# Sixteen-head linear attention: the small attention matmuls go in pairs between the single matmuls of the dense groups

## What was changed

The bunches of 8 or 16 small matmuls between the dense groups are gone. Each dense group now takes a function `small(G, kc)` and calls it after each of its 8 matmuls; it places one pair of small matmuls there, or none. The product with v goes into fill 0, that with the state into fill 1, the scores of the next chunk into fills 2 and 3 (four pairs each), the state's update into fill 4. VectorE's masks, ScalarE's evacuation of the state and the semaphores move to match. The matmuls themselves, and their number, stay. The first chunk's scores stay in bunches.

The core of the diff (`gate` and `up` are changed as `projection` is; the semaphore of a dense group is raised at its last matmul as before):

```
-            def projection(T, idx):
+            def projection(T, idx, small=None, G=0):
...
                     for kc in range(DC):
                         ins = e.matmul(ps[:, b, :], wqk[:, oc // 2, kc, (oc % 2) * P:(oc % 2 + 1) * P],
                                        x_fm[:, T % 2, kc, :], start=(kc == 0), stop=(kc == DC - 1))
+                        if kc == DC - 1:
+                            ins.then_inc(sem["proj"], 1)
+                        if small:
+                            small(G, kc)
...
-            def scores(G, half):
+            def scores(G, pair):
+                T, c, half, q = G // 4, G % 4, pair // 4, pair % 4
...
+                if q == 0 and 2 * G + half > 0:
                     e.wait_ge(sem["mask"], 2 * G + half)
-                for h in range(8 * half, 8 * half + 8):
...
+                for r in range(2):
+                    ins = e.matmul(ps[:, SC + r, q * P:(q + 1) * P],
+                                   qk[T % 2][64 * r:64 * r + 64, 8 + pair, c * P:(c + 1) * P],
+                                   qk[T % 2][64 * r:64 * r + 64, pair, c * P:(c + 1) * P],
                                    start=(q == 0), stop=(q == 3), skip_group_check=True)
-                ins.then_inc(sem["sc"], 1)
-
-            def attend(G):
+                if q == 3:
+                    ins.then_inc(sem["sc"], 1)
+
+            def next_scores(G, kc):
+                if G + 1 < CHUNKS and kc < 4:
+                    scores(G + 1, kc)
+
+            def more_scores(G, kc):
+                if G + 1 < CHUNKS and 2 <= kc < 6:
+                    scores(G + 1, kc + 2)
+
+            def intra(G, pair):
...
+                for r in range(2):
+                    h = 2 * pair + r
+                    ins = e.matmul(ps[64 * r:64 * r + 64, YO + pair // 4, (pair % 4) * P:(pair % 4 + 1) * P],
                                    v[T % 2][:, c, h * 64:(h + 1) * 64], at_sb[:, G % 2, at_slot(h), :],
                                    start=(pair % 4 == 0), stop=(g == 0), skip_group_check=True)
...
+            def cross(G, pair):
...
+                for r in range(2):
+                    ins = e.matmul(ps[64 * r:64 * r + 64, YO + pair // 4, (pair % 4) * P:(pair % 4 + 1) * P],
+                                   S_sb[64 * r:64 * r + 64, pair * 64:(pair + 1) * 64],
+                                   qk[T % 2][64 * r:64 * r + 64, pair, c * P:(c + 1) * P],
+                                   start=False, stop=True, skip_group_check=True)
...
-            def update_state(G):
+            def state(G, pair):
...
+                for r in range(2):
+                    h = 2 * pair + r
+                    ins = e.matmul(ps[64 * r:64 * r + 64, ST, pair * 64:(pair + 1) * 64],
                                    k_tm[:, G % 2, h * 64:(h + 1) * 64], v[T % 2][:, c, h * 64:(h + 1) * 64],
                                    start=False, stop=(g == 14), skip_group_check=True)
...
             for G in range(CHUNKS):
-                more = G + 1 < CHUNKS
-                if more:
-                    scores(G + 1, 0)
-                fill(G, 0)
-                attend(G)
-                update_state(G)
-                fill(G, 1)
-                if more:
-                    scores(G + 1, 1)
-                fill(G, 2)
-                if more:
+                fill(G, 0, intra)
+                fill(G, 1, cross)
+                fill(G, 2, next_scores)
+                if G + 1 < CHUNKS:
                     k_transposes(G + 1)
-                fill(G, 3)
+                fill(G, 3, more_scores)
                 out_projection(G)
-                fill(G, 4)
+                fill(G, 4, state)
                 if G > 0:
                     x1_transposes(G - 1)
                 fill(G, 5)
```

On VectorE the masks follow the scores (before fills 2 and 3 in its own order), and on ScalarE the copy of the state follows fill 4:

```
                 fill(G, 4)
+                if (G + 1) % 16 > 0:
+                    e.wait_ge(sem["S"], s_evacs(G + 1))
+                    e.activation(S_sb[:], ps[:, ST, :], AF.Copy).then_inc(sem["Sev"], 1)
                 square(G)
                 root(G)
```

More of the change, by code:

```diff
@@ L186, in projection, with gate @@
                                        wv[:, n2, kc, :], start=(kc == 0), stop=(kc == DC - 1))
-                ins.then_inc(sem["proj"], 1)
-            def gate(f, hc):
+                        if kc == DC - 1:
+                            ins.then_inc(sem["proj"], 1)
+                        if small:
+                            small(G, kc)
+            def gate(f, hc, small=None, G=0):
                 n = 24 * f + hc
@@ L208, in gate, with up @@
                                    x1_fm[:, f % 2, :, kc, :], start=(kc == 0), stop=(kc == DC - 1))
-                ins.then_inc(sem["g"], 1)
-            def up(f, hc):
+                    if kc == DC - 1:
+                        ins.then_inc(sem["g"], 1)
+                    if small:
+                        small(G, kc)
+            def up(f, hc, small=None, G=0):
                 n = 24 * f + hc
@@ L222, in up, with fill @@
                                    x1_fm[:, f % 2, :, kc, :], start=(kc == 0), stop=(kc == DC - 1))
-                ins.then_inc(sem["u"], 1)
-            def fill(G, k):
+                    if kc == DC - 1:
+                        ins.then_inc(sem["u"], 1)
+                    if small:
+                        small(G, kc)
+            def fill(G, k, small=None):
                 T, idx = G // 4, 6 * (G % 4) + k
                 if T < TILES - 1:
-                    projection(T + 1, idx)
+                    projection(T + 1, idx, small, G)
@@ L229, in fill @@
                 elif idx % 2 == 0:
-                    gate(0, idx // 2)
+                    gate(0, idx // 2, small, G)
                 else:
-                    up(0, idx // 2)
-            def scores(G, half):
-                T, c = G // 4, G % 4
-                if c == 0 and half == 0:
+                    up(0, idx // 2, small, G)
+            def scores(G, pair):
+                T, c, half, q = G // 4, G % 4, pair // 4, pair % 4
+                if c == 0 and pair == 0:
                     e.wait_ge(sem["kev"], 8 * T + 8)
@@ L238, in scores @@
                     e.wait_ge(sem["qev"], 8 * T + 8)
-                if 2 * G + half > 0:
+                if q == 0 and 2 * G + half > 0:
                     e.wait_ge(sem["mask"], 2 * G + half)
-                for h in range(8 * half, 8 * half + 8):
[L242 to L245, removed]
-                                   start=(q == 0), stop=(q == 3), skip_group_check=True)
@@ L247, in scores @@
-                ins.then_inc(sem["sc"], 1)
-            def attend(G):
-                T, c, g = G // 4, G % 4, G % 16
[L251 to L257, removed]
+                for r in range(2):
+                    ins = e.matmul(ps[:, SC + r, q * P:(q + 1) * P],
+                                   qk[T % 2][64 * r:64 * r + 64, 8 + pair, c * P:(c + 1) * P],
+                                   qk[T % 2][64 * r:64 * r + 64, pair, c * P:(c + 1) * P],
+                                   start=(q == 0), stop=(q == 3), skip_group_check=True)
@@ new lines, in scores @@
+                if q == 3:
[7 more added lines that the diff above has]
+            def intra(G, pair):
+                T, c, g = G // 4, G % 4, G % 16
+                if pair == 0:
+                    e.wait_ge(sem["mask"], 2 * G + 2)
+                    e.wait_ge(sem["vev"], 8 * T + 2 * c + 2)
+                    if G > 0:
+                        e.wait_ge(sem["res"], G)
+                for r in range(2):
+                    h = 2 * pair + r
+                    ins = e.matmul(ps[64 * r:64 * r + 64, YO + pair // 4, (pair % 4) * P:(pair % 4 + 1) * P],
@@ L258, in attend @@
                                    v[T % 2][:, c, h * 64:(h + 1) * 64], at_sb[:, G % 2, at_slot(h), :],
                                    start=(pair % 4 == 0), stop=(g == 0), skip_group_check=True)
-                if g > 0:
-                    e.wait_ge(sem["Sev"], s_evacs(G))
[L262 to L267, removed]
@@ L268, in attend @@
-                ins.then_inc(sem["y"], 1)
-            def update_state(G):
+                if g == 0 and pair == 7:
+                    ins.then_inc(sem["y"], 1)
+            def cross(G, pair):
+                T, c, g = G // 4, G % 4, G % 16
+                if g == 0:
+                    return
+                if pair == 0:
+                    e.wait_ge(sem["Sev"], s_evacs(G))
+                for r in range(2):
[3 more added lines that the diff above has]
+                                   start=False, stop=True, skip_group_check=True)
+                if pair == 7:
+                    ins.then_inc(sem["y"], 1)
@@ L273, in update_state @@
                     return
[L274 to L282, removed]
+                if pair == 0:
+                    e.wait_ge(sem["ktev"], G + 1)
+                    if g == 0:
+                        if G > 0:
+                            e.wait_ge(sem["Sev"], s_evacs(G - 1))
```

(23 more changed lines are left out.)

## The computation

```
# x: (16, 2048, 1024) float32; 16 heads of 64; no softmax, so the attention is linear
q, k, v = split(x @ Wqkv_w.T + Wqkv_b);  k = k / 8
y   = ((q @ k.T) * causal) @ v                  # per head
x1  = layernorm(x + y @ out_w.T + out_b)
g, u = x1 @ (w_gate / 127).T, x1 @ (w_up / 127).T      # int weights, hidden 3072
out = layernorm(x1 + (silu(g) * u) @ (w_down / 127).T)
```

## Where the time went without the edit

| | before |
|---|---|
| median of 3 runs | 1583.89 us (1582.6 to 1584.71) |
| the profiled execution's own time | 1582.62 us |
| span of its slowest core | 1581.0 us |
| TensorE (PE) busy | 1549.6 us, 98% of the span |
| chain that ended last | PE 96%, DMA 3%, POOL 1% |
| VectorE, ScalarE, GpSimd busy | 27%, 24%, 11% |
| granted TensorE clock, cores 0 to 7 | 0.996 to 0.998 |

### Its profile

One profiled execution on the slowest core, in us unless ns is written; L12 is line 12 of the kernel. 1 busy time (PEld: TensorE's weight loads), 2 busy tenths in 40 slices (PEclk: granted clock), 3 DMA queues, 4 the chain that ended last, 5 costly groups with the idle time before them and its releaser, 6 DMA issues.

```text
span 1581.0 us, 23465 instructions; the slowest of 8 cores (1576.5 to 1581.0 us)
## 1 busy us (share of the span) xinstructions
PE 1549.6 (98%) x9154; PEld 726.8 (46%) x9154; DVE 429.1 (27%) x801; ACT 376.0 (24%) x581; POOL 175.8 (11%) x159
## 2 busy tenths in 40 slices
PE   5899999999999999999999999999999999999997
PEld 2344555545554554444444444444444444444443
DVE  1334434344444432122112112212112111212111
ACT  1132332323222243121112113112112112112111
POOL 2122222321211120010000000000000000000001
PEclk9999999999999999999999999999999999999999
DMA  9968776763311372511011011011012002002001
GB/s 141 174 136 161 145 143 131 151 124 94 105 55 54 101 247 94 180 67 40 1 67 41 1 60 47 1 41 67 1 40 68 0 21 87 1 8 74 0 1 54
DMA packets 38891, 119.49 MB, mean 76 GB/s; under 512 B 3840, under 2 KB 3840, under 8 KB 37760
## 3 DMA queue, kind: packets, MB, share of 16 engines
q1 hardware_dynamic: 28992, 81.81, 15.3%
q0 software_dynamic: 9792, 36.18, 14.7%
HBM read 120.59 MB, written 48.23 MB: 107 GB/s over the span
## 4 chain that ended last, share of the span: by engine, by line
PE 96%; DMA 3%; POOL 1%; ACT 0%; issue 0%; DVE 0%; POOLq 0%; DVEq 0%; ACTq 0%
PE ps L334 21%; PE ps L207 21%; PE ps L221 21%; PE ps L174 13%; PE ps L185 7%; PE ps L293 7%; DMA wv_bf<-wv 3%; PE ps L243 1%; PE ps L257 1%; PE ps L264 1%; PE ps L304 1%; PE ps L313 1%; PE ps L282 1%; POOL wqk_bf L595 0%; ACT sqs L525 0%
## 5 line engine op out<-in xcount | busy, mean ns | idle before, releaser
L221 PE MATMUL ps<-x_fm,wgu 128*128 128x512 bf16 x1536 | 362.9, 379 | 1.0 <-DVE h_fm L396 1.0
L207 PE MATMUL ps<-x_fm,wgu 128*128 128x512 bf16 x1536 | 362.9, 379 | 0.0
L334 PE MATMUL ps<-wd_bf,h_fm 128*128 128x512 bf16 x1536 | 332.8, 379 | 0.0
L396 DVE TENSOR_TENSOR h_fm<-silu_s,ps 128x512 bf16<-128x512 bf16 x192 | 132.1, 688 | 500.6 <-PE ps L221 467.0
L174 PE MATMUL ps<-x_fm,wqk_bf 128*128 128x512 bf16 x1024 | 242.8, 383 | 16.7 <-DMA wqk_bf<-wqk 16.6
L334 PEld LDWEIGHTS ps<-wd_bf,h_fm 128*128 128x128 bf16 x1536 | 150.3, 98 | 181.2
L207 PEld LDWEIGHTS ps<-x_fm,wgu 128*128 128x128 bf16 x1536 | 149.8, 98 | 180.2
L221 PEld LDWEIGHTS ps<-x_fm,wgu 128*128 128x128 bf16 x1536 | 149.6, 98 | 180.1 <-issue 1.4
L512 ACT ACTIVATE silu_s<-ps 128x512 bf16<-128x512 f32 x192 | 114.6, 597 | 480.2 <-PE ps L207 480.0
L525 ACT ACTIVATE sqs<-h1f 128x1024 bf16<-128x1024 f32 x64 | 67.5, 1054 | 375.0 <-DVE h1f L432 297.1
L174 PEld LDWEIGHTS ps<-x_fm,wqk_bf 128*128 128x128 bf16 x1024 | 94.0, 98 | 122.0 <-issue 20.6
(11 more groups left out here) (52 smaller groups left out, 557.7 us busy)
## 6 DMA issues: line engine op xcount, KB each, us to landing
xr<-x SPq DMA_DIRECT2D x32, 512.0 KB, 3.9
out<-h1f SPq DMA_DIRECT2D x32, 512.0 KB, 2.6
x_fm<-xT POOLq DMA_DIRECT2D x8, 1024.0 KB, 11.8
x1t_scr<-x_tm SPq DMA_DIRECT2D x32, 256.0 KB, 2.4
x1f_scr<-x1f SPq DMA_DIRECT2D x32, 256.0 KB, 3.2
wgu_scr<-wgu POOLq DMA_DIRECT2D x16, 512.0 KB, 8.6
x_fm<-x1f_scr SPq DMA_DIRECT2D x8, 1024.0 KB, 6.0
wgu<-wgu_scr SPq DMA_DIRECT2D x4, 2048.0 KB, 13.9
```

The source lines that it names most:

```text
L207: ins = e.matmul(ps[:, b, :], pairs[hc // 4][:, 0, kc, (hc % 4) * P:(hc % 4 + 1) * P], x1_fm[:, f % 2, :, kc, :], start=(kc == 0), stop=(k ...
L221: ins = e.matmul(ps[:, b, :], pairs[hc // 4][:, 1, kc, (hc % 4) * P:(hc % 4 + 1) * P], x1_fm[:, f % 2, :, kc, :], start=(kc == 0), stop=(k ...
L334: ins = e.matmul(ps[:, b + n2, :], h_fm[:, hc, cc * P:(cc + 1) * P], wd[:, hc, n2 * 512:(n2 + 1) * 512], start=(hc == 0), stop=(hc == H3C ...
L396: e.tensor_tensor(h_fm[:, hc, :], silu_s[:, n % 2, :], ps[:, gu_bank(f, hc) + 1, :], ALU.mult).then_inc(sem["h"], 1)
```

## On the chip

Slower: a run takes 12.1% more time than it did.

| | before | after |
|---|---|---|
| median | 1583.42 us | 1773.26 us |
| lowest to highest, 4 runs each | 1582.6 to 1584.71 | 1773.07 to 1773.59 |
| ratio, 95% interval | | 1.1205 [1.1191, 1.1219] |
| span of the profiled execution's slowest core | 1581.0 us | 1772.0 us |
| start of the last output-projection matmul | 613.3 us | 804.2 us |

The kernel is 12% slower. Every kernel time of this document is from an execution with a granted TensorE clock of 0.996 or more on every core. All of the 191 us by which the span grew stand in the attention part: the stretch behind the last chunk's output projection is as long as it was. Four lines of the page after: the span, the busy time of the engines, TensorE's granted clock in 40 slices, and the chain that ended last by engine.

The account below looks back on a forecast made before the run. TensorE's start-to-start time was taken to bound the attention part. 241 us added by 984 lone pairs, less 76 us for bunches that go away, gave +165 us: 1749 us, range 1690 to 1785.

Parts of the forecast that it names:

- What bounds the kernel: Attention part: TensorE busy without a hole, so a small matmul costs its start-to-start time; VectorE and ScalarE add no wait.
- The border, read from a trace that has few of them: TensorE, dense to small matmuls and back: 0.31 us in, 0.15 us out, round trip costing about 0.19 us.
- The term that was small: Each of 984 moved pairs puts 0.31 + 0.15 - 0.216 = 0.245 us between two dense matmuls, 241 us together.
- What the bunches had cost: Time that goes away: 62 score bunches at 0.33 + 0.10 and about 31 long bunches at 1.51 + 0.10, 76 us.
- The strongest way to the other side: Border cost belongs to a bunch; lone pairs cost 0.055 us, 54 us replacing 76, giving 1562 us; chance of faster 0.07.

## Looking back

### Why the prediction was right, and which term was small

The prediction was 1749 us in a range of 1690 to 1785; the kernel took 1773.26 us against 1583.42 before (ratio 1.1205, 95% interval 1.1191 to 1.1219). The added time was put at 165 us and measured at 190.

**The main cause.** TensorE pays about 0.2 us for each round trip from the dense matmuls, which use the whole 128x128 array, to the small ones, which use halves or quarters of it. About 0.1 us of it lies on either side, over the step that a dense matmul or a pair takes anyway. Before, a chunk made three such round trips; after the change it makes one for every pair, 984 in the whole kernel that were parts of bunches. The proof is three kernels that keep the changed order of the other engines. With all pairs of a dense group together behind its 8 matmuls the kernel took 1589.6 to 1589.9 us, so 183 us of the added 190 belong to the placing between single matmuls. With two pairs after every second dense matmul, half as many round trips, it took 1663.5 to 1663.9 us: 109.6 us for 492 round trips, 0.22 us each. With the pairs where the change puts them, but on the whole array (the heads of a pair mixed), it took 1604.87 us, although the two matmuls of a pair then stream one behind the other: without a change of split the placing costs only the streams.

**What bounds the kernel.** The prediction held that TensorE's time from start to start bounds the attention part, and that the engines behind it would add no wait. Right: in the trace after the change the view of TensorE's waits is empty from 150 to 700 us, and the part behind the last chunk's output projection took 967.8 us against 967.7.

**The border, read from a trace that has few of them.** The prediction read 0.31 us from the last dense matmul to the first small one and 0.15 us from the last pair to the next dense one, beside a dense step of 0.216 us, and took both for costs of a border. Right in kind: after the change the steps are 0.31 to 0.32 us and 0.15 to 0.18 us.

**The term that was small.** A place, that is one pair between two dense matmuls, was put at 0.245 us, 241 us for 984. Measured, as medians of all places in the trace after the change, a dense matmul with its pair takes 0.499 us where the pair multiplies by v, 0.496 with the state, 0.484 for scores and 0.472 for the update. Less 0.216, that is 0.26 to 0.28 us a place, and over the 256, 240, 248 and 240 places 267 us. Of the missing 26 us about 17 are in the exit, the step from the pair to the next dense matmul. The prediction took 0.15 us, read from the last pair of a bunch of scores; a lone pair takes 0.18 with v and with the state, 0.16 for scores and 0.15 for the update. A lone pair is also the first of its bunch, and in the kernel before the first step of a bunch was the longer one, 0.08 us for the product with v against 0.06 later. The other 9 us are in the entry, the step from the dense matmul to the pair, 0.32 us in place of 0.31. What the bunches had cost, 76 us in the sum, was right: 267 less the 191 us by which the span grew is 76, and the steps around the bunches in the trace before add up to the same.

**The strongest way to the other side.** The argument for a faster kernel held that a lone pair's weights would load behind the dense matmul, so that a pair would cost only 0.055 us and the kernel come to 1562 us. In the trace after the change the load of a pair on a split array starts with its own matmul, 0.32 us after the dense one, at all 984 places. On the whole array it does start early, 0.22 us ahead of its matmul. The overlap that this argument needs is there, but not across a change of split.

**The price of a change of split.** It is 0.22 us for a round trip here, and 0.09 us between two different splits in the kernel before, where the product with v (128 rows by 64 columns) is followed by the product with the state (64 by 64). The Trainium skill, "TensorEngine Tiling (Array Packing)", section "Key Properties", says that "Mode switching requires drain", where the mode is the way in which the array is tiled. The runs fit that rule, since time was lost at the changes of split and not on the whole array; that the time is a drain no run shows.

**What stays open.** Whether the 0.1 us on a side is the emptying of the array or the weight load that starts late was not separated; both come and go with the change of split in every run. One reading speaks against the late load alone: with the pairs on the whole array, the dense matmul behind a pair of the update started only 0.03 us after its own load had begun, and nothing was added to the step.

### What to carry to other kernels

Matmuls that split the array belong together, one kind after the other, and the fewer borders to whole-array matmuls the better: count the borders, price both sides of each from steps between starts (here 0.31 us against 0.216 on the way in, 0.15 against 0.06 on the way out), and multiply. A price read at a bunch can be too low for a lone matmul, here by about a tenth. In this kernel TensorE had no holes between its long matmuls, so short ones placed there could fill nothing; what the placing would be worth where there are holes no run shows. A busy share of 98% says nothing on this, since it was 98% with and without the added 191 us; compare the steps from start to start of the same matmul in and out of the mixed stretch.

### What the runs showed of the hardware that was not expected

A border is paid between two different splits as well (0.15 us against a step of 0.06 in the kernel before), and not only between small and dense matmuls. Two whole-array matmuls of 128 columns placed between 512-column ones cost nothing beyond their stream, 0.11 us in the median of all places, although the second one's weight load, and that of the dense matmul behind it, start only 0.05 us ahead. And the start of a load follows the split: without a change of it, before and after, a load started with the matmul before its own (0.21 us ahead behind a dense one, in the median); across a change it started with its own matmul, at most 0.005 us ahead, at all 984 places.
